# Moving the routing buffers of an attention and soft-MoE kernel, and widening its bias matmul

## What was changed

The logits and combine weights move from the raw ring to the memory of the keys and values (a plain view over both halves), the transposed dispatch weights to `shared`, the high and low dispatch weights and the second batch's routing input to the keys and values too; the experts' small buffers are arranged anew there. The places of the ring are taken in order. SyncE loads the pieces of expert 1 once the embeddings are transposed, those of expert 2 once the last probabilities are, and each later piece as soon as its place is free. GpSimd now makes all low halves of expert 2 and VectorE the gate of expert 3, and the lists of ScalarE and VectorE are put in the same regular order from expert 1 on. `pick` and `bias_rows` have 128 rows, of which those from 32 on are zero. At the start SyncE waits until the first context has landed before it issues the loads of Wq, Wv and what follows.

```diff
-PLACES = (0, 2, 1)
+PLACES = (0, 1, 2)
...
+    with nc.sbuf_tensor("logits", [P, 2, IC * MP + MT * INNER], F32) as kv_plain:
+        pass
     kv_hi, kv_lo = halves("keys_values", [P, IC * MP + MT * INNER])
...
-    bias_rows = sb("bias_rows", [2 * E, 2, F], F32R)
-    pick, pick_f32 = sb("pick", [2 * E, E], F32R), sb("pick_f32", [2 * E, E])
+    bias_rows = sb("bias_rows", [P, 2, F], F32R)
+    pick, pick_f32 = sb("pick", [P, E], F32R), sb("pick_f32", [P, E])
...
-    logits = [cols(flat_raw, piece * PIECE, ES, rows=N) for piece in (3, 5)]
+    logits = [kv_plain[0:N, half, 0:ES] for half in range(2)]
     comb = logits
-    dispT = cols(flat_raw, 4 * PIECE, ST, N)
+    dispT = cols(shared, 1024 - ST * N, ST, N)
...
-    disp_hi, disp_lo = both(flat_w, 4 * PIECE, ES, rows=N)
+    disp_hi, disp_lo = both((kv_hi, kv_lo), IC * MP, ES, rows=N)
...
-    x2_hi, x2_lo = zip(both(flat_ctxT, 0, D, rows=N), both(flat_w, WO * PIECE, D, rows=N))
+    x2_hi, x2_lo = zip(both(flat_ctxT, 0, D, rows=N), both((kv_hi, kv_lo), ES, D, rows=N))
...
-        return e <= 1 or e <= 3 and piece == GATE or piece == DOWN
+        return e <= 2 or piece == DOWN
...
         load_ctx(0)
         sp.dma_start(x_in, x.rearrange("b n d -> n b d")).then_inc(s_x_in, 16)
+        sp.wait_ge(s_ctx_in[0], 16)
         load_weight(sp, WQ, Wq)
...
         for piece in range(3):
             load_piece(0, piece)
+        sp.wait_ge(s_w_lo[WO], 1)
+        sp.wait_ge(s_seT, 4)
+        for piece in range(3):
+            load_piece(1, piece)
         sp.wait_ge(s_made, turn("p", 1, 2 * MT - 1))
         for piece in range(3):
-            load_piece(1, piece)
-        sp.wait_ge(s_made, turn("c", 0, 1))
-        sp.wait_ge(s_csum, 1)
-        load_piece(2, GATE)
-        sp.wait_ge(s_d_t, 2 * B)
-        load_piece(2, UP)
+            load_piece(2, piece)
         for e in range(RING, E):
             for piece in range(3):
-                if e == RING and piece == DOWN:
-                    sp.wait_ge(s_made, turn("c", 1, 1))
-                    sp.wait_ge(s_csum, 2)
-                    load_piece(2, DOWN)
                 sp.wait_ge(*lower_done(e - RING, piece))
                 load_piece(e, piece)
...
-            pe.matmul(dst, pick[:, e:e + 1].to_broadcast([2 * E, R]), bias_rows[:, w, :], start=True, stop=False)
+            pe.matmul(dst, pick[:, e:e + 1].to_broadcast([P, R]), bias_rows[:, w, :], start=True, stop=False)
...
             elif e == 1:
+                act.wait_ge(s_o_t, B)
+            elif e == 2:
                 act.wait_ge(s_made, turn("a", 1, 1))
-            elif e == 2:
-                act.wait_ge(s_made, turn("s", 1, 3))
...
+        pool.memset(raw(bias_rows[:]), 0.0).then_inc(s_zero, 1)
```

More of the change, by code:

```diff
@@ L160, in build @@
     ctxT_hi, ctxT_lo = zip((ctxT0_hi, ctxT0_lo), both(flat_w, 8 * PIECE, DC, MP))
-    x2_hi, x2_lo = zip(both(flat_ctxT, 0, D, rows=N), both(flat_w, WO * PIECE, D, rows=N))
+    x2_hi, x2_lo = zip(both(flat_ctxT, 0, D, rows=N), both((kv_hi, kv_lo), ES, D, rows=N))
     gate = cols(shared, 0, 2, F)
     hid = cols(shared, 1024, 2, F)
[L166 to L169, removed]
+    hT_hi, hT_lo = both((kv_hi, kv_lo), IC * MP, 2, FC, R)
+    eo_hi, eo_lo = both((kv_hi, kv_lo), 0, 2, B, D)
+    bd_hi, bd_lo = both((kv_hi, kv_lo), IC * MP + 2 * FC * R, D, rows=E)
+    cs_hi, cs_lo = both((kv_hi, kv_lo), IC * MP + 2 * FC * R + D, B, N, rows=E)
     neg_max, row_sum, inv_sum = sb("neg_max", [N, H]), sb("row_sum", [N, H]), sb("inv_sum", [N, H])
@@ L191, in build @@
     s_seT_hi, s_seT_lo = sem("seT_hi_ready"), sem("seT_lo_ready")
+    s_zero = sem("bias_rows_cleared")
     s_bias_in, s_bias_step, s_bias = sem("biases_loaded"), sem("biases_rounded"), sem("biases_ready")
@@ L562, in keep_clock @@
             for _ in range(times):
-                pe.matmul(bank(free), pick[:, 0:1].to_broadcast([2 * E, R]), bias_rows[:, 0, :], start=True, stop=True)
+                pe.matmul(bank(free), pick[:, 0:1].to_broadcast([P, R]), bias_rows[:, 0, :], start=True, stop=True)
         warm_up(8)
@@ L801, in dispatch_exps @@
             need(act, s_d_t, 2 * (b - 1) + half + 1)
+            if b == 0:
+                act.wait_ge(s_seT_lo, 4)
             for t in range(4 * half, 4 * half + 4):
@@ L862, in output_hi @@
             need(act, s_cb_t, B * (e // 2 - 1))
+            if e == 0:
+                act.wait_ge(s_csum, 1)
             for b in range(B):
@@ L940, in _ @@
         expert_hi(2, GATE)
+        expert_hi(2, UP)
         hidden_gate(1)
         hidden_hi(0)
-        expert_hi(2, UP)
+        expert_hi(2, DOWN)
         combine_hi(1, 0)
         for e in range(1, E):
-            if e > 3:
+            if e > 1:
                 hidden_gate(e)
@@ L949, in _ @@
                 expert_hi(e + 2, GATE)
-            if e > 2 and e + 1 < E:
+            if 2 <= e < E - 1:
                 expert_hi(e + 1, DOWN)
@@ L957, in _ @@
                 combine_hi(1, 1)
-            if e <= 2:
-                hidden_gate(e + 1)
-                expert_hi(e + 1, DOWN)
             if e + 2 < E:
@@ L1186, in output_lo @@
             dve.wait_ge(s_eo_hi, e + 1)
+            if e == 0:
+                dve.wait_ge(s_csum, B)
             for b in range(B):
@@ L1291, in _ @@
         hidden(1)
-        expert_lo(2, UP)
         combine_lo(1, 0)
         for e in range(1, E):
-            if e > 3:
+            if e > 1:
                 hidden(e)
-            if e > 2 and e + 2 < E:
+            if e + 2 < E:
                 expert_lo(e + 2, GATE)
@@ L1302, in _ @@
                 sums_lo()
-            if e <= 2:
-                hidden(e + 1)
             if e == 1:
                 combine_lo(1, 1)
-            if e == 2:
-                expert_lo(4, GATE)
             if e + 2 < E:
@@ L1374, in split_biases @@
             pool.wait_ge(s_bias_step, 2)
-            pool.tensor_tensor(bias_rows[:], raw(bias_rounded), bias_in, ALU.add).then_inc(s_bias, 1)
+            pool.wait_ge(s_zero, 1)
+            pool.tensor_tensor(bias_rows[0:2 * E], raw(bias_rounded), bias_in, ALU.add).then_inc(s_bias, 1)
         def scale_gain():
@@ L1441, in _ @@
         normalise_combine(1)
-        expert_lo(2, GATE)
-        expert_lo(3, GATE)
-        for e in range(2, E):
+        for piece in range(3):
+            expert_lo(2, piece)
+        for e in range(3, E):
             expert_lo(e, DOWN)
```

## What the kernel has to compute

```python
def layer(x, ctx_1024, ...):
    x = x + xattn(layernorm(x), ctx_1024, Wq, Wk, Wv, Wo, bo)   # 8 heads of 64, 375 keys
    x = x + ffn(layernorm(x), norm_g, norm_b, slot_g, slot_b, scale, slot_embeds, Wg, bg, Wu, bu, Wd, bd)

def ffn(...):                        # E, S, F = 16 experts, 64 slots, 512
    x = layernorm(x) * norm_g + norm_b
    se = (layernorm(slot_embeds) * slot_g + slot_b) * scale
    logits = einsum("bnd,esd->bnes", x, se)
    dispatch = softmax(logits, axis=1)                          # over tokens
    combine = softmax(logits.reshape(b, n, -1), axis=-1)        # over all slots
    slots = einsum("bnd,bnes->besd", x, dispatch)
    gate = gelu(einsum("besd,edf->besf", slots, Wg) + bg)
    up = einsum("besd,edf->besf", slots, Wu) + bu
    eout = einsum("besf,efo->beso", gate * up, Wd) + bd
    return einsum("bns,bso->bno", combine, eout)
```

## Where the time went without the edit

| what | before |
|---|---|
| time, median of 3 runs (lowest to highest) | 224.01 us (219.79 to 224.19) |
| time of the profiled execution | 221.28 us |
| span of its slowest core (all cores) | 219.6 us (213.4 to 219.6) |
| busy over the span: PE / DVE / ACT / POOL | 86% / 65% / 62% / 51% |
| busy in 98.00 to 114.00 us: PE / DVE / ACT / POOL | 14.26 / 10.53 / 14.49 / 10.13 us |
| busy in 160.30 to 172.80 us (two experts): PE / DVE / ACT / POOL | 12.50 / 9.20 / 9.40 / 6.96 us |
| PE's wait for the first context | 6.3 us |
| loads of expert 1 / 2 gate / 3 gate / 4 gate issued at | 69.28 / 101.78 / 102.76 / 113.83 us |

### Profiler output for the unedited kernel

How to read it: one execution, slowest core, us unless ns; L and a number is a source line. 1 busy time by engine, 2 the same in 40 slices (tenths; PEclk the granted TensorE clock), 3 DMA queues, 4 the chain that set the end, 5 groups by cost and what they waited for, 6 DMA issues and landing times.

```text
span 219.6 us, 3690 instructions; the slowest of 8 cores (213.4 to 219.6 us)
## 1 busy us (share of the span) xinstructions
PE 188.3 (86%) x1000; PEld 147.8 (67%) x1000; DVE 142.8 (65%) x240; ACT 135.9 (62%) x262; POOL 112.8 (51%) x86
## 2 busy tenths in 40 slices
PE   3159999947988699899899689999999999999951
PEld 2149966827778676556577376787777778787751
DVE  0061698698768537896586478957768877676322
ACT  0094457833677637698994568647787677775330
POOL 2047949994644674009556086362556665456100
PEclk9999999995899969999999965999999999999997
DMA  5974940000001700002929996999568887400001
GB/s 117 264 231 107 275 142 3 0 0 3 0 0 37 233 21 1 0 3 65 270 70 235 322 290 193 294 285 359 184 242 263 286 276 249 147 0 0 0 3 42
DMA packets 21543, 30.27 MB, mean 138 GB/s; under 512 B 1722, under 2 KB 12250, under 8 KB 21524
## 3 DMA queue, kind: packets, MB, share of 16 engines
q1 hardware_dynamic: 21252, 29.51, 44.4%
q10 hardware_dynamic: 272, 0.52, 1.0%
HBM read 29.80 MB, written 0.23 MB: 137 GB/s over the span
## 4 chain that ended last, share of the span: by engine, by line
PE 55%; DVE 10%; issue 9%; DMA 8%; ACT 8%; POOL 7%; ACTq 0%; SPq 0%; DVEq 0%; POOLq 0%
PE banks L383 16%; PE banks L385 13%; PE banks L384 13%; PE banks L637 5%; DMA weights_raw<-in_L_ffn_Wg 4%; DMA shared<-in_ctx 4%; POOL weights_raw L1387 4%; PE banks L649 3%; DVE weights_lo L968 2%; ACT weights_hi L717 2%; PE banks L563 2%; DVE keys_values_lo L968 2%; POOL weights_raw L1398 1%; ACT keys_values_hi L717 1%; POOL weights_lo L1364 1%
## 5 line engine op out<-in xcount | busy, mean ns | idle before, releaser
L1359 POOL TENSOR_TENSOR weights_lo<-weights_raw,weights_hi 128x1024 fp32r<-128x1024 f32 x22 | 66.3, 3019 | 47.0 <-ACT weights_hi L717 46.9
L717 ACT ACTIVATE weights_hi<-weights_raw 128x1024 fp32r<-128x1024 f32 (+1 forms) x53 | 53.4, 1036 | 6.3 <-DMA weights_raw<-in_L_ffn_Wg 5.7
L968 DVE TENSOR_TENSOR keys_values_lo<-banks,keys_values_hi 64x256 fp32r<-64x256 f32 (+4 forms) x60 | 30.5, 521 | 27.1 <-ACT keys_values_hi L717 26.1
L717 ACT ACTIVATE keys_values_hi<-banks 64x256 fp32r<-64x256 f32 (+4 forms) x60 | 26.7, 458 | 30.2 <-PE banks L385 28.1
L968 DVE TENSOR_TENSOR weights_lo<-weights_raw,weights_hi 128x1024 fp32r<-128x1024 f32 (+1 forms) x27 | 38.2, 1418 | 3.0 <-ACT weights_hi L717 2.8
L383 PE MATMUL banks<-weights_hi,slots_hi 128*128 128x512 f32 x64 | 29.6, 463 | 0.0
L385 PE MATMUL banks<-weights_hi,slots_lo 128*128 128x512 f32 x64 | 26.1, 408 | 0.0
L384 PE MATMUL banks<-weights_lo,slots_hi 128*128 128x512 f32 x64 | 26.1, 407 | 0.0
L383 PE MATMUL banks<-weights_hi,keys_values_hi 128*128 128x256 f32 (+1 forms) x76 | 22.1, 291 | 4.1 <-DVE keys_values_lo L968 4.0
L717 ACT ACTIVATE weights_hi<-banks 125x448 fp32r<-125x448 f32 (+4 forms) x29 | 14.0, 494 | 16.7 <-PE banks L482 7.0
L385 PE MATMUL banks<-weights_hi,keys_values_lo 128*128 128x256 f32 (+1 forms) x76 | 21.8, 287 | 0.0
(11 more groups left out here) (157 smaller groups left out, 388.6 us busy)
## 6 DMA issues: line engine op xcount, KB each, us to landing
weights_raw<-in_L_ffn_Wg SPq DMA_DIRECT2D x16, 512.0 KB, 6.7
weights_raw<-in_L_ffn_Wu SPq DMA_DIRECT2D x16, 512.0 KB, 7.1
weights_raw<-in_L_ffn_Wd SPq DMA_DIRECT2D x16, 512.0 KB, 6.5
weights_raw<-in_L_ffn_slot_embeds SPq DMA_DIRECT2D x1, 1024.0 KB, 13.6
weights_raw<-in_L_xattn_Wk ACTq DMA_DIRECT2D x1, 512.0 KB, 8.8
weights_raw<-in_L_xattn_Wq SPq DMA_DIRECT2D x1, 512.0 KB, 10.9
weights_raw<-in_L_xattn_Wv SPq DMA_DIRECT2D x1, 512.0 KB, 11.8
weights_raw<-in_L_xattn_Wo SPq DMA_DIRECT2D x1, 512.0 KB, 7.8
```

Source lines behind the costliest of these rows:

```text
L717: return act.activation(dst, src, ACT.Copy, **kw)
L968: return dve.tensor_tensor(dst, src, raw(hi), ALU.subtract)
L1359: pool.tensor_tensor(w_lo[:, at, :], wraw[:, at, :], raw(w_hi[:, at, :]), ALU.subtract).then_inc(s_ws_lo_pool[piece], 1)
```

## Forecast, written ahead of the run

The prediction took TensorE to set the pace from about 126 us on; bias rows 9.5, late load 6.5 and start 2, minus 1 for ScalarE, take 17 us off 221: about 204 us, 196 to 214 in 8 cases of 10.

## Measured

Change in run time: -6.4%.

The kernel after takes 207.24 us (median of 4 runs, 207.10 to 207.61), the kernel before beside it 223.24 us (219.79 to 224.19). The ratio is 0.9356, with a 95% interval of 0.9305 to 0.9407. The profiled executions took 221.28 and 207.3 us, their slowest cores 219.6 and 205.7 us.

The account below looks back on a forecast made before the run.

Parts of the forecast that it names:

- The price of the rows: Around each bias matmul: changing between 32 and 128 rows costs 0.4 us twice in an expert, 0.8 us, gone at 128 rows.
- The count of experts: From about 126 us on: TensorE paces twelve experts, so the 128-row bias matmul saves 9.5 us over them.
- the stall: TensorE's 2.6 us idle in ten microseconds, after expert 4's gate is issued at 113.83 us and lands 9.33 us later.
- The late load: Expert 4's gate, issued only at 113.83 us: loads tens of microseconds earlier save TensorE's idle time and lost clock, 6.5 us.
- the half clock: Ten microseconds after TensorE's idle time near expert 4's gate: its clock falls to a mean of 0.58, costing 4.2 us more.
- The start: First context, 8.96 us beside five larger loads: alone with x and Wk it lands some 4 us earlier; 2 us counted.
- ScalarE's stretch: 98 to 114 us, ScalarE busy 14.49 of 16: nothing gained; with expert 1's high halves waiting for the output projection, minus 1 us.

## Afterwards

### Why the prediction was right in its sum and wrong in some of its steps

The forecast was 204 us, from a typical 221, in a range of 196 to 214; measured were 207.24 us, 0.9356 of before. The main cause of the gain is the 128-row bias matmul: with 32 rows put back, the changed kernel takes 215.6 us, 8.4 more, and with the 128 rows as the only change to the old kernel it takes 211.2 us, 9.0 less than the 220.3 beside it. The rest of the change brings the remaining 4 to 5 us: 211.2 to 207.2 us on top of the rows, and 220.3 to 215.6 without them.

- **The price of the rows: right in mechanism and size.** The forecast read the starts around the bias matmul, 0.42 and 0.34 us where 0.22 is usual, took the change between 32 and 128 rows for their cause, and priced it at 0.8 us per expert. The kernel after has 0.24 and 0.24 us; with 32 rows of the same buffers and the same broadcast column the slots are 0.42 and 0.34 us again. Seven matmuls of 32 rows in a row take 1.89 us and seven of 128 rows 1.78 us, so it is the change that costs and not the rows as such. Over the eight experts from the eighth to the fifteenth an expert takes 5.45 us where it took 6.24: 0.79 us. The Trainium skill, in "TensorEngine Tiling (Array Packing)", section "Key Properties", says that a change of the tiling mode drains TensorE. If a 32-row matmul among 128-row ones is such a change, the trace agrees: it costs some 0.1 us going in and 0.3 us from its own start on.
- **The count of experts: wrong for the changed kernel.** The forecast let twelve experts be paced by TensorE. With the stall gone, VectorE is busy 26.83 of the 27 us from 114 to 141 us, TensorE works without a gap only over the last ten experts, and the gates of experts 2 to 6 lie at the same times within 0.8 us with 32 rows and with 128. Put back to 32 rows, the changed kernel loses 6.6 us from the gate of expert 7 to that of 15 and 1.6 us in all the rest. The whole, 8.4 to 9.0 us, is near the 9.5 forecast partly by luck: in the old kernel, 128 rows alone gained 1.4 us ahead of expert 3, outside the twelve experts.
- **The late load: right in mechanism, too large in size.** The forecast put 6.5 us on the idle time and the half clock that follow the late gate of expert 4. Both are gone, and with the loads put back late in the new kernel they return and cost 6 us (213.1 to 213.3 us). But that kernel waits longer for them than the old one did, 7.08 us in one piece for expert 2's down. Against the old kernel, the loads, the new order and the start together brought 4.0 to 4.6 us, where the forecast had 6.5 + 2 - 1 = 7.5. The step that failed is that TensorE would go on at its full pace once the loads were early: VectorE, busy without a rest from 114 to 141 us, leaves TensorE idle for 2.3 us there, and the gates of experts 3, 4 and 5 start 6.4, 5.7 and 6.5 us after the one before, where 5.1 and 5.8 us alternate later on. One of VectorE's two subtractions of weights takes 2.8 to 3.1 us there instead of 1.2, as GpSimd subtracts at the same time. The half clock was priced at 4.2 us: with 128 rows alone in the old kernel TensorE idles 6.5 us from 120 to 140 us and still has a mean clock of 0.83 in the second half, where it was 0.58, so that term does not simply follow from the late load. What each of the two was worth alone was not measured.
- **The start: wrong.** The forecast had the first context land 4 us earlier without company and counted 2 us. It landed 0.43 us earlier on the slowest cores of the two traces, and in the mean of the eight cores its first transpose starts 1.1 us earlier. The changed kernel without the wait takes 207.47 us against 207.20, a difference within the spread; its cores span 204.5 us in the mean against 203.5, so the wait gives 1.0 us, but to cores that do not set the time. The company of the other loads, on which the forecast put the 4 us, was only a small part of what made the landing long (and of the loads issued beside it before, four were larger and not five: Wk, which stays, Wq, Wv and the embeddings); it took 8.5 us without it, at a mean of 103 GB/s for the first 11 us.
- **ScalarE's stretch: near in its sum, its reason not shown.** The forecast subtracted 1 us for ScalarE's later work on expert 1 and for the stretch where ScalarE is nearly full, and expected no gain there. ScalarE is busy 14.58 of 16 us from 98 to 114 us, and the gate of expert 3 starts at 120.85 us instead of 120.20, although TensorE is busy only 12.64 us in those 16 instead of 14.26. But in the old kernel with 128 rows alone, ScalarE is as full (14.54 us) and the gate of expert 3 starts 1.36 us earlier, so a full ScalarE does not by itself keep the rows from paying there. From 114 us on it is VectorE that is full in the changed kernel.

What stays open: how the 4 to 5 us of the rest divide between early loads and the new order of the lists, since the run with late loads and new lists loses more there than the old kernel did (its gate of expert 3 starts at 128.73 us, in the old kernel at 120.20), and early loads with the old lists were not tried; and how much of VectorE's stretch would be won back if GpSimd's subtraction did not fall on VectorE's, which was not tried.

### What to carry to other kernels

Read the starts of neighbouring matmuls in a stretch where TensorE has no gap: a matmul with few rows between matmuls of 128 cost 0.4 us here, more than its own slot, and padding its operands with zero rows gave 8.4 to 9.0 of some 220 us for one clearing of 0.94 us on an idle engine. Price such a term only over the part where the engine will still set the pace after the change, and look for the engine that is next to full there, with its durations in the company that it will have. A load that blocked those behind it in one queue brought idle time and a lower clock behind it here, 6 us when it was put back; ask which buffers hold such a load back, and move them. Read a lead at the start on all cores, and ask whether the slowest one gets it.

### What the runs showed of the hardware beyond what was expected

- **The change of rows costs, not the rows.** Seven matmuls of 32 rows in a row took 1.89 us and seven of 128 rows 1.78 us, but one of 32 rows between those of 128 cost 0.38 us more than one of 128 rows. Three slots bear it: that of the matmul ahead (0.33 instead of 0.23 us), its own and the next. The step from 112 to 128 rows cost nothing, and six matmuls of 16 rows together among those of 128 cost as much as the one of 32, some 0.36 us.
- **Two subtractions that exclude each other.** VectorE's of 128 x 1,024 takes 1.21 us alone and 2.01 to 3.10 us beside GpSimd's, and in five of five cases in which GpSimd's had begun first it ended 1.07 to 1.09 us after GpSimd's did.
- **A wait at the start bought little.** With the loads of Wq, Wv, the second context, the biases and the embeddings held back, the first 11 us moved 103 GB/s instead of 191, and the context of 375 KB still took 8.5 us. In the mean of eight cores its first transpose starts at 9.03 us with the wait and at 10.55 us without it.
- **A clock between the two levels.** In the traced execution of the kernel without the first wait, four cores (0, 1, 6 and 7) were granted 0.81 of full speed from some 65 us on, in work without gaps too, and their spans were some 9 us longer. On the same chip one more execution of that kernel was like it, and its two others, and two of the changed kernel with its loads put back late, had mean clocks of 0.83 to 0.85 on cores 2 and 3 alone; on another chip it was not seen. The Trainium skill, in "TensorE: Matmul & The Clock Gate", Part 1, "The HAM clock gate", names a limiter of peak current that holds a whole die (cores 0 to 3 or 4 to 7) at 13/16 of its clock, that is 0.8125, while several of its cores run dense matmuls. The level agrees with the 0.81 measured; the reach does not, as here it was two cores of each die, or two of one, while all eight did the same work, and the measurement decides. Why it held in these executions and not in the others no run here explains.
